# Handing x in turned as well, centring the query weights, and scaling on GpSimd in a one-core attention and expert kernel

### What does this kernel compute?

```python
x = x + tanh(g_xattn) * xattn(layernorm(x), ctx, ctx, mask, Wq, bq, Wk, bk, Wv, bv, Wo, bo)
x = x + tanh(g_ffn)   * ffn(layernorm(x), Wr, br, W1, W2)

# x 4 x 1024 x 256, ctx 4 x 64 x 256, all f32; 16 heads of 16
def xattn(q, k, v, mask, ...):
    scores = einsum(heads(q @ Wq.T + bq), heads(k @ Wk.T + bk)) / sqrt(16)
    scores = where(mask == 0, -1e9, scores)
    return (softmax(scores) @ heads(v @ Wv.T + bv)) @ Wo.T + bo

def ffn(x, Wr, br, W1, W2):           # 8 experts, 256 -> 1024 -> 256
    route = sigmoid(x @ Wr + br)      # each row goes to the expert of its largest route
    return max(route) * gelu(x @ W1[e]) @ W2[e]
```

### Which lines change?

The host hands in x a second time, turned (`xT`). The mean over the input channels is taken out of the query weights once (on TensorE and VectorE), so the mean of x need not be subtracted. The 512 scales of a block go to memory and come back spread to all partitions, and GpSimd multiplies the turned block by them. ScalarE's two passes over x, TensorE's turning and ScalarE's two copies are gone. Some orders change: on TensorE the last row scores come between contexts and denominators and the router's logits behind the turned maxima; the first load of the Gelu table on ScalarE comes before `x1_copy`; for the first block VectorE takes moments later; in the last tile step the other tile's second half is ended earlier, and a store waits only for its own half.

```diff
+        rstd_d = nc.dram_tensor("rstd_d", (NBLK, BLK), f32, kind="Internal").ap()
+        xT_v = xT.rearrange("(c p) (k n) -> k p c n", p=P, n=BLK)
 # SyncE
-                    wait(sp, s["xn_ready"], T * (n.k - 1))
+                    wait(sp, s["stat_ready"], T * (n.k - 1))
+                def load_turned(n):
+                    wait(sp, s["xnT_ready"], HC * (n.k - 1))
+                    sp.dma_start(xc[n.h][:], xT_v[n.k]).then_inc(xT_in[n.h], 16)
+                def spread_scales(n):
+                    sp.wait_ge(s["rstd_ready"], n.k + 1)
+                    sp.dma_start(rstd_d[n.k].rearrange("(p t) -> p t", p=P), rs[:]).then_inc(s["rstd_out"], 16)
+                    sp.wait_ge(s["rstd_out"], 16 * (n.k + 1))
+                    wait(sp, s["xnT_ready"], HC * (n.k - 1))
+                    sp.dma_start(rows[n.h][:], rstd_d[n.k:n.k + 1, :].partition_broadcast(P)).then_inc(rstd_in[n.h], 16)
 # GpSimd
-                    pool.tensor_scalar(nm[:], mv[:, :, 0], -1.0, None, ALU.mult).then_inc(s["negated"], 1)
+                def scale_x(n):                      # in the step: behind norm2_scale(c) and batch_keys(a), ahead of scatter(d)
+                    pool.wait_ge(rstd_in[n.h], 16 * (n.m + 1))
+                    pool.wait_ge(xT_in[n.h], 16 * (n.m + 1))
+                    wait(pool, s["q_done"], HC * n.k)
+                    for c in range(HC):
+                        pool.tensor_tensor(xnT[:, c, :].rearrange("p (t q) -> p t q", t=T), xc[n.h][:, c, :].rearrange("p (t q) -> p t q", t=T),
+                                           rows[n.h][:].rearrange("p (q t) -> p t q", t=T), ALU.mult).then_inc(s["xnT_ready"], 1)
                 def store(b):
-                    pool.wait_ge(s["o_ready"], b.v0 + b.n)
+                    pool.wait_ge(s["o_ready"], b.v0 + 1)
...
                     for t in range(b.n):
+                        pool.wait_ge(s["o_ready"], b.v0 + t + 1)
 # ScalarE
-                def norm1(n):                        # 4 x (x - mean), 4 x (scale), each 128x256
-                def xn_copy(a, c):
-                    act.copy(xnT[:, c, :], X[c][:]).then_inc(s["xnT_ready"], 1)
                     if b is not None:
                         exps(b, 1)
+                    if b is not None and b.k == LAST.k:
+                        warm(ACT.Gelu, 0)
                     if c is not None:
                         x1_copy(c)
...
-                warm(ACT.Gelu, 0)
                 early_turned(first)
 # VectorE
+                    dve.wait_ge(s["setup_pe"], 3)
+                    su.add(dve.tensor_tensor(wq[:], wq[:], O[0][:, 0:H].unsqueeze(1).broadcast_to([P, HC, H]), ALU.subtract))
-                    elif after is not None:
+                    elif after is not None and not (a is not None and a.k == 0):
                         moments(after)
...
                         maxes(a, 3)
+                    if a is not None and a.k == 0:
+                        moments(after)
...
                         hidden_low(a, 0)
+                        if a.k == NT - 1:
+                            output(b, 1)
                         hidden_low(a, 1)
-                        output(b, 1)
+                        if a.k < NT - 1:
+                            output(b, 1)
 # TensorE
+                for c in range(HC):
+                    mm = pe.matmul(O[0][:, 0:H], mean_w[:], wq[:, c, :], start=(c == 0), stop=(c == HC - 1))
-                def turn_x(a, c):                    # 4 x transpose of 128x128, for c = 0 and 1
                     if b is not None:
-                        values(b, 1)
+                        contexts(b, 1)
+                    if a is not None:
+                        token_scores(a, 3)
+                    if b is not None:
+                        denominators(b, 1)
+                    if a is not None:
+                        turn_maxima(a)
                     if c is not None:
                         logits(c)
-                    if a is not None:
-                        token_scores(a, 3)
-                    if n is not None:
-                        turn_x(n, 0)
-                    if a is not None:
-                        turn_maxima(a)
-                    if n is not None:
-                        turn_x(n, 1)
...
                     turn_hidden(a, 0)
-                    second_layer(b, 1, range(4, 6))
+                    mid = FC if a.k == NT - 1 else 6
+                    second_layer(b, 1, range(4, mid))
                     turn_hidden(a, 1)
-                    second_layer(b, 1, range(6, FC))
+                    if mid < FC:
+                        second_layer(b, 1, range(mid, FC))
```

More of the change, by code:

```diff
@@ L111 @@
 assert sum(tile_halves(k) == 1 for k in range(NT)) == SINGLES
-POOL_CONST, TAB_CONST, KEYS_DVE, QUERIES_DVE, VALUES_DVE, SETUP_DVE = 21, 9, 6, 10, 20, 25
+POOL_CONST, TAB_CONST, KEYS_DVE, QUERIES_DVE, VALUES_DVE, SETUP_DVE = 21, 9, 6, 11, 21, 26
 class Chain:
@@ L136, in end, with build @@
         assert self.n == self.per, (self.n, self.per)
-def build(nc, x, ctxT, mask, maskT, g_xattn, g_ffn, WqT, bq, WkT, bk, WvT, bv, WoT, bo, Wr, br, W1, W2, out):
+def build(nc, x, xT, ctxT, mask, maskT, g_xattn, g_ffn, WqT, bq, WkT, bk, WvT, bv, WoT, bo, Wr, br, W1, W2, out):
     f32, f32r, bf16, i32 = mybir.dt.float32, mybir.dt.float32r, mybir.dt.bfloat16, mybir.dt.int32
@@ L234, in build @@
         rs = sb("rs", [P, T], f32, A)
-        nm = sb("nm", [P, T], f32, A)
-        xn = sb("xn", [P, T, H], f32, A)
+        xc = [sb(f"xc{i}", [P, HC, BLK], f32, A) for i in range(2)]
+        rows = [sb(f"rows{i}", [P, BLK], f32, A) for i in range(2)]
         xnT = sb("xnT", [P, HC, BLK], f32, A)
@@ L302, in build @@
             "pool_const", "tab_const", "setup_dve", "setup_act", "setup_pe",
-            "tmask_ready", "kmask_ready", "xb_done", "rstd_ready", "x_centred", "negated", "rstd2_ready", "k_ready", "v_ready",
-            "stat_ready", "xn_ready", "xT_done", "xnT_ready", "q_done", "rows_in0", "rows_in1", "rows_in2", "den_ready", "zT_done", "q_hi", "q_ready",
+            "tmask_ready", "kmask_ready", "xb_done", "rstd_ready", "rstd_out", "rstd_in0", "rstd_in1", "xT_in0", "xT_in1", "rstd2_ready", "k_ready", "v_ready",
+            "stat_ready", "xnT_ready", "q_done", "rows_in0", "rows_in1", "rows_in2", "den_ready", "zT_done", "q_hi", "q_ready",
             "tok_scored", "max_done", "mxT_done", "mx_ready",
@@ L318, in build @@
         m_in = [s["m_in0"], s["m_in1"]]
+        xT_in, rstd_in = [s["xT_in0"], s["xT_in1"]], [s["rstd_in0"], s["rstd_in1"]]
         scat = [s["scat0"], s["scat1"]]
@@ L424, in step @@
                         load_x(Blk(n.k + 1))
+                    if n is not None:
+                        spread_scales(n)
+                    if n is not None and n.k + 1 < NBLK:
+                        load_turned(Blk(n.k + 1))
                     if n is not None and n.k > 0:
@@ L438, in _ @@
                 const("wv_in", bv_b, bv.partition_broadcast(P))
+                load_turned(Blk(0))
                 load_masks(Blk(0))
@@ L603, in norm1_scales @@
                 def norm1_scales(n):
-                    wait(pool, s["stat_ready"], T * (n.k + 1))
-                    wait(pool, s["x_centred"], T * n.k)
-                    pool.tensor_scalar(nm[:], mv[:, :, 0], -1.0, None, ALU.mult).then_inc(s["negated"], 1)
-                    wait(pool, s["xn_ready"], T * n.k)
+                    wait(pool, s["rstd_out"], 16 * n.k)
                     rstd(n, mv, ve, rs[:], s["stat_ready"], s["rstd_ready"], s["eps1"])
+                def scale_x(n):
[5 more added lines that the diff above has]
+                                           rows[n.h][:].rearrange("p (q t) -> p t q", t=T), ALU.mult).then_inc(s["xnT_ready"], 1)
                 def keys(m):
@@ L685, in step @@
                         batch_keys(a)
+                    if n is not None:
+                        scale_x(n)
                     if a is not None and a.k == 0:
@@ L753, in gates @@
                     act.activation(tgt[:], tg[:], ACT.Tanh).then_inc(s["setup_act"], 1)
-                def norm1(n):
[L757 to L766, removed]
-                def xn_copy(a, c):
-                    act.wait_ge(s["xT_done"], HC * a.k + c + 1)
-                    wait(act, s["q_done"], HC * a.k)
-                    act.copy(xnT[:, c, :], X[c][:]).then_inc(s["xnT_ready"], 1)
                 def q_hi(a):
@@ L826, in route_exp, with warm @@
                     act.activation(ez[:], z[:], ACT.Exp, scale=-1.0).then_inc(s["ez_ready"], 1)
+                def warm(function, n):
+                    act.activation(warmed[:, n:n + 1], padding[:, 0:1], function)
                 def step(n, a, b, c, d):
@@ L840, in step @@
                         route_exp(d)
-                    if n is not None:
-                        norm1(n)
                     if b is not None:
                         exps(b, 1)
+                    if b is not None and b.k == LAST.k:
```

(33 more changed lines are left out.)

### What did one profiled run look like?

The page is one execution under the profiler, slowest core; times in us unless marked ns, Lnnn a source line. Parts: engine busy times, 40 slices in busy tenths (PEclk is TensorE's granted clock), DMA queues, the critical chain, the costliest instruction groups (busy, mean ns, idle before and its releaser), DMA issues.

```text
span 487.5 us, 8604 instructions
## 1 busy us (share of the span) xinstructions
PE 440.7 (90%) x3022; PEld 345.1 (71%) x3022; DVE 369.5 (76%) x696; ACT 296.3 (61%) x467; POOL 187.2 (38%) x199
## 2 busy tenths in 40 slices
PE   4799999998989897969999899999999999999990
PEld 3453555554545453548889899999999999899990
DVE  3745979899999889795822888868888697778850
ACT  4436656565646534356425878777877777877840
POOL 7493316182828272362731224113240242222411
PEclk9989999999999999899999999999999999999996
DMA  6355130313112022492575874858859667496400
GB/s 185 118 179 156 39 108 1 108 45 110 54 55 89 0 89 95 130 317 89 175 232 198 276 234 138 297 194 292 257 162 325 217 218 273 170 345 225 124 0 22
DMA packets 56331, 77.25 MB, mean 158 GB/s; under 512 B 9163, under 2 KB 47180, under 8 KB 56289
## 3 DMA queue, kind: packets, MB, share of 16 engines
q1 hardware_dynamic: 52272, 65.51, 41.8%
q0 software_dynamic: 4016, 11.20, 6.4%
HBM read 65.50 MB, written 11.77 MB: 159 GB/s over the span
## 4 chain that ended last, share of the span: by engine, by line
PE 73%; DVE 14%; ACT 6%; issue 3%; DMA 1%; SPq 0%; POOL 0%; DVEq 0%; ACTq 0%; POOLq 0%
PE O L1769 12%; PE S L1734 7%; PE T L1734 7%; PE X L1429 6%; PE S L1540 6%; DVE smax L1048 5%; PE S L1747 4%; DVE w_l L1332 3%; PE O L1429 3%; PE O L1681 3%; PE S L1473 3%; PE O L1523 3%; ACT w_h L909 2%; PE O L1525 2%; DVE h_l L1354 2%
## 5 line engine op out<-in xcount | busy, mean ns | idle before, releaser
L735 POOL DMA_INDIRECT out<-o,o_idx x33 | 56.0, 1697 | 152.4 <-DVE o L1368 119.4
L1769 PE MATMUL O<-w_h,h_h 128*128 128x256 f32 x264 | 77.2, 293 | 1.8 <-DVE h_l L1354 1.8
L1769 PE MATMUL O<-w_l,h_h 128*128 128x256 f32 x264 | 74.5, 282 | 0.0
L1769 PE MATMUL O<-w_h,h_l 128*128 128x256 f32 x264 | 74.5, 282 | 0.0
L1058 DVE RECIPROCAL rden<-den 128x512 f32<-128x512 f32 x16 | 53.6, 3348 | 0.8
L1337 DVE TENSOR_TENSOR w_l<-w_raw,w_h 128x2048 fp32r<-128x2048 f32 x20 | 45.8, 2289 | 9.0 <-ACT w_h L914 8.9
L1769 PEld LDWEIGHTS O<-w_h,h_h 128*128 128x128 f32 x264 | 50.4, 191 | 2.3 <-issue 2.0
L1332 DVE TENSOR_TENSOR w_l<-w_raw,w_h 128x2048 fp32r<-128x2048 f32 (+1 forms) x21 | 45.7, 2181 | 8.1 <-ACT w_h L909 8.1
L1048 DVE TENSOR_REDUCE smax<-S 128x8 f32<-128x512 f32 x64 | 41.3, 685 | 12.7 <-PE S L1475 12.4
L1769 PEld LDWEIGHTS O<-w_l,h_h 128*128 128x128 f32 x264 | 50.4, 191 | 0.3
L1769 PEld LDWEIGHTS O<-w_h,h_l 128*128 128x128 f32 x264 | 50.3, 190 | 0.0
(11 more groups left out here) (259 smaller groups left out, 1175.9 us busy)
## 6 DMA issues: line engine op xcount, KB each, us to landing
w_raw<-W SPq DMA_DIRECT2D x46, 1024.0 KB, 7.0
g<-bins SPq DMA_DIRECT2D x16, 260.0 KB, 2.7
xt<-x SPq DMA_DIRECT2D x8, 512.0 KB, 3.5
pay<-x SPq DMA_DIRECT2D x8, 512.0 KB, 4.8
bins<-padding POOLq DMA_DIRECT2D x2, 1170.0 KB, 8.9
mi<-mask SPq DMA_DIRECT2D x8, 128.0 KB, 3.7
miT<-maskT SPq DMA_DIRECT2D x8, 128.0 KB, 4.4
g<-bins SPq DMA_DIRECT2D x7, 130.0 KB, 7.5
```

The source lines that it names most:

```text
L735: pool.indirect_dma_start(out=out_rows, out_offset=bass.IndirectOffsetOnAxis(ap=o_idx[b.h][:, t:t + 1], axis=0), in_=o_sb[b.h][:, t, :], i ...
L1769: mm = pe.matmul(O[t][:, 0:H], hh[b.h][:, f, z], ww[b.h][:, f, :], start=(f == 0 and n == 0), stop=(f == FC - 1 and n == 2))
```

### How fast was the old version?

| what | before |
|---|---|
| median of three runs | 488.17 us (486.76 to 489.66) |
| profiled execution: its own time / its span | 489.19 us / 487.5 us |
| busy: PE, DVE, ACT, POOL | 440.7, 369.5, 296.3, 187.2 us |
| first query matmul starts | 16.93 us |
| one step of the pipeline, from 124.0 to 148.0 us | 24.0 us; PE 22.39, DVE 22.11, ACT 13.95, POOL 13.12 us busy |
| last tile phases, from 295.0 to 452.0 us | 157.0 us; PE 154.07 us busy |
| mean granted clock of TensorE | 0.985 |

### Faster or slower?

The kernel now needs 14.3% more time.

The kernel went from 488.92 us (486.76 to 489.85, 4 runs beside it) to 558.0 us (556.47 to 562.34, 4 runs): a ratio of 1.1427 with a 95% interval of 1.1377 to 1.1478. It is 14% slower, far outside the range of 482.8 to 490.5 us.

A forecast was written before the change was run, and what follows sets the result against it. A ring through VectorE, whose last maxima TensorE awaits, was taken as the bound. Plus 2.7 less 1.3 less 2.3, with some of the 2.7 us absorbed, gave about -1.5 us: 486.5 us, range 482.8 to 490.5.

The forecast's parts named there:

- The step that failed: Block pipeline: the scales' trip through memory has some 14 us and is hidden, except at the start.
- I count nothing for the removals in the steady steps: Block pipeline: turning x off TensorE and work off ScalarE saves hardly any step time, since VectorE's last maxima set it.
- The multiplies were priced too low: GpSimd, behind the second norm's scales: both multiplies take about 2.4 us, adding 2.7 us at most over three steps.
- The placement: Every second step, four 400 ns key products precede GpSimd's multiplies, ending them at about 148.9 us; queries start 0.9 us late.
- The start: First block: the scales' round trip is not hidden and delays the first queries by 1 to 3 us.
- moving moments: First block, VectorE: moments moved behind the maxima, 1.8 us, give about the start's delay back.
- The two terms outside the pipeline: Gelu table load leaves the chain ahead of the early tiles, 1.28 us; last store starts about 2.3 us sooner.
- The rival named: GpSimd's strided multiply twice as slow: seven steps 1.5 to 3 us late, about 499 us; slower by over 0.5%: chance 0.20.

### Why was the prediction wrong?

**The main cause: a load queued behind a wait.** The changed kernel took 558.0 us and the kernel before 488.9. In its trace SyncE sends the scales, the spread rows, the turned x, the masks and the residual's rows one after the other, from 136.74 to 140.41 us, in the order of its program. The change put the wait for the scales of block n, and their trip to memory and back, ahead of the load of the rows that the same step's bias add and residual need. With that one load issued ahead of the trip, and nothing else altered, the kernel took 507.3 us: 50.7 of the 69 us. With the order kept and the wait and trip taken out it took 500.1 us. With a wait for the scales as the only edit to the kernel before, GpSimd waits 27.4 us for the same load and the kernel took 500.5 us, against 490.0 us beside it. The Trainium skill, "DMA: Bandwidth & Descriptors", "Rules for kernel authors", says to issue a transfer early and wait for it late; the trace shows the opposite happening to `pay<-x`, with 58.7 us of waits on GpSimd in five steps.

**The step that failed** is "the round trip of the scales through memory has some 14 us and is hidden, except at the start". It looked only at the consumer of the trip, GpSimd's multiply, and there it holds from block 3 on, where the multiplies wait for no spread row; for the first three blocks they wait 24.7 us. It did not ask what else stands behind the trip in SyncE's program. The kernel shows it: the issue of the residual's rows comes after it in the same step, and the step's own bias add and residual need them. The trace of before showed it too: the load was issued 134.87 us into it, 4.9 us behind the start of that step's bias add, so it served the bias add of the next step, at 152.65 us; SyncE ran a step ahead, which a wait for the present step's scales does not allow.

**"I count nothing for the removals in the steady steps"** held where it can be read. With the load early and the multiplies cut to 16 of 512 columns, two steady steps took 23.33 and 23.46 us, as before (23.33 and 23.48), though ScalarE and TensorE had their passes over x taken off. The other three such steps were 0.2 to 0.9 us longer than before, and none was shorter. So TensorE's busy share of 93% in a step of the kernel before was no bound. That the bound is the wait for VectorE's last maxima fits the trace and was not tried.

**The multiplies were priced too low.** The forecast took 2.4 us for the pair from the bias add's 2440 ns for 1024 columns, and 2.7 us in all, from three steps whose queries start 0.9 us late (its own terms, 144.68 + 1.6 + 2.4, give 0.7 us). They take 3.0 us (1529 ns each for 512 columns). With the load early, cutting them was worth 9.3 us; with the load late, 16.7 us. There the scales, their trip, the load, the bias add, the multiplies, the scatter and the next block's scales follow one another in a ring, so each of them lengthens the step. The placement was read rightly for the steps in which GpSimd makes four key products ahead of the multiplies: in that early-load kernel those three grew by 2.5, 1.7 and 1.4 us and the first plain one by nothing; a later plain step grew by 2.4 us, which was not forecast. A price that the forecast left out is on VectorE. In the early-load kernel its product `ctxn<-cn,rden` took 1.71 us in each step with key products, where it starts during a multiply, and 0.69 us in those steps of the kernel before. In the plain step that grew, a comparison of 32 columns took 2.30 us in place of 0.17; it starts during GpSimd's bias add and ends with it:

```profile
146.98 2.35 POOL L612 TENSOR_TENSOR pay<-pay,bo_b 128x1024 f32<-128x1024 f32 x1
147.09 2.30 DVE L1121 TENSOR_TENSOR eq<-pr,pm 128x32 f32<-128x32 f32 x1
```

In the plain step that cost nothing the comparison took 0.17 us. What these delays are worth was not tried apart from the multiplies, and the kernel before has smaller ones. The Trainium skill, "GPSIMD Engine Reference", section "3.1 Elementwise — side-by-side cycle accounting", has 4497 ns for a two-input add of 2048 columns; the bias add's 2348 ns for 1024 agrees within 5%, and the multiply at 3.0 ns a column is 30% dearer than that add. Its scales are read with a stride of four elements; whether that is the reason was not tried.

**The start** was to be 1 to 3 us late, given back by moving moments. The first queries start 7.5 us later (24.46 for 16.93 us). Block 1 is 6.7 us late (40.85 for 34.16), so 0.8 us is given back at first, but block 2 is 9.2 us late. Three terms and the multiplies, 3.0 us, make the late start. From the timeline, the scales end at 8.62 us, and SyncE sends them at 11.83 us, behind the constant loads; the readback is issued at 17.39 us, because 2 KB going out needed 5.6 us; then the spread rows land at about 21.3 us, 3.9 us behind that issue:

```profile
7.58 1.04 POOL L621 TENSOR_TENSOR rs<-ve,half_exp 128x4 f32<-128x4 f32 x1
...
11.83 0.51 SPq L416 DMA_DIRECT2D rstd_d<-rs  x1
...
17.39 0.32 SPq L419 DMA_DIRECT2D rows<-rstd_d  x1
...
21.32 2.99 POOL L632 TENSOR_TENSOR xnT<-xc,rows 128x512 f32<-128x512 f32 x2 [12.70 <-DMA rows<-rstd_d]
```

**The two terms outside the pipeline held, but not all of them reached the time.** In the chain of waits of the changed kernel, the stretch from the last denominators to the early tiles' first layer shrank from 4.33 to 2.84 us, 1.5 us for the forecast 1.3. From the end of the last tile's first layer to the end of the span it went from 18.69 to 16.83 us, 1.9 us for the forecast 2.3. Together they are 3.4 us, yet only 1.0 us was won behind the start of block 7's queries: from there to the last denominators it took 2.2 us more (41.3 for 39.15 us). The last store no longer waits for the one before it:

```profile
537.67 1.43 PE O L1774 x12
...
544.54 0.49 DVE o L1375
...
545.91 0.97 POOL out L762
```

**The rival named** (a multiply twice as slow, 499 us) pointed at the wrong part. The multiplies were a quarter slower than forecast, and with all but 16 of 512 columns cut and the load still late the kernel took 541.4 us, so they do not make 69 us.

**What is left** with the load early and the multiplies all but left out is 497.9 us against 489.1. The queries' starts share it out: block 0 is 8.2 us late (25.12 for 16.93), block 2 8.5 us and block 7 10.5 us (182.27 for 171.79), and 1.9 us is won behind that. So the late start is most of it; no run removes the start alone.

### What carries over to other kernels?

When an engine's program gains a wait, read what stands behind that wait in the same program, and not only who needs the thing waited for: a queue of loads that ran a step ahead can be pulled into the present step by one line. Put loads that depend on nothing ahead of a wait for computed data. And a busy share of 90% on one engine does not make work taken off it worth anything; look for what it waits for at the end of the step. After a wait is taken out, look for the next one in the same program: with the scales' wait and trip taken out here, the wait for a free buffer of the turned x still held the load, and GpSimd waited 10.6 us for it.

### What did the runs show of the hardware that was not expected?

- A 2 KB write from 128 partitions to memory (`rstd_d<-rs`) took 1.4 us in the middle of a step, with no load issued in the 4 us before it (issued at 136.74, next issue at 138.16 us) and 5.6 us beside the loads of the start.
- The same 512 KB load of rows was on its way for 4.0 to 4.6 us in three steps of the kernel with the wait alone, and 5.9 to 9.0 us in the changed kernel, where a spread of 256 KB, 512 KB of turned x, two masks and another 512 KB of x are issued within 3 us around it. With the turned x left out it took 5.2 to 8.0 us.
- GpSimd's two-input multiply of 512 f32 columns with one strided input took 1529 ns, 3.0 ns a column; its add of 1024 columns without such an input took 2348 ns, 2.3 ns a column.
- VectorE's work was held while GpSimd ran a two-input operation. A comparison of 32 columns took 1.59, 2.30 and 1.88 us in three steps where it started during GpSimd's bias add, each time ending within 0.1 us of it, and 0.17 us where it did not. The kernel before has it too: an addition of 1.0 to 32 columns (`e<-ez`) took 1.37 us beside the bias add at 129.95 us, and 0.18 us in a step where it ran clear of it.
- TensorE's granted clock was lower in the steps where it waited: 0.83 on average from 128 to 168 us of the changed kernel, against 1.00 (2.4 GHz) from 124 to 148 us before. A row-score matmul took 0.77 us at 152.35 us, the first behind a wait of 11.7 us, and one of the same shape 0.47 us at 157.82 us. PE's busy time is up by 13.1 us over the whole span with fewer instructions, which the lower clock explains. The longer waits come first and the clock adds to them; how much of the 69 us it makes was not separated. The window from 128 to 168 us:

```profile
128.00:168.00 40.00, 25.87 (x153) 13.49 (x153) 24.08 (x52) 11.14 (x24) 17.47 (x19) 0.83 0.28 67
```

The columns are the stretch, its length, the busy time of PE, PEld, DVE, ACT and POOL with their instructions, PE's granted clock, the DMA share and GB/s.
